# Another written order for the expert part of a one-core attention and expert block, and a ScalarE step for its finished rows

## The chip, the core and the metric

The kernel runs on one core of a Trainium2 chip. The metric is the time of one execution in microseconds (us) on the device. It is measured in several runs, and the median counts. PE is TensorE (PEld its weight loads), DVE is VectorE, ACT is ScalarE, POOL is GpSimd, and SP issues most transfers.

## What is computed

4096 tokens (8 sequences of 512) of width 256 go through causal attention with 16 heads, a residual sum and a layer norm. Then comes a shared gated unit for all tokens and one of 7 expert units for each token, with a hidden width of 704, a second residual sum and a second layer norm.

```python
x = layernorm(x + attention(x))
shared = swiglu(x, sw1, sw2, sw3)              # silu(x @ w1.T) * (x @ w3.T) @ w2.T
probs  = sigmoid(clip(x @ router_w.T + bias))  # 7 experts
p, sel = top_1(probs)
total  = 0.5 + p
y = 0.5 / total * shared + p / total * swiglu(x, ew1[sel], ew2[sel], ew3[sel])
x = layernorm(x + y)
```

## The kernel before

**Stages.** A tile is 128 tokens, so there are 32 tiles (TT). Attention and the first layer norm take the first 478 us of the trace. The rest, called the expert part here, works on 70 tiles (FT): 32 of the tokens in their own order with the shared weights, then 38 (RT) of the tokens sorted by expert, each with the weights of its expert. An expert gets as many tiles as its tokens fill.

**A tile's work on TensorE.** A float32 number is carried as a high part and a low part, and each product is three matmul passes. The rows must stand transposed, so a sorted tile first has two transposes of its input (called xT here; a shared tile has its transposed input already). Then come 12 matmuls for the gate half into PSUM banks 1 and 2 (gate), 12 for the linear half into banks 3 and 4 (lin), six transposes of the product into banks 5 and 6 (hT), and 17 matmuls with the third weight into bank 7 (down).

**The other engines.** After gate, ACT makes the silu. After lin, DVE multiplies both into `f_h` (two instructions; the product). After hT, ACT writes the high part `hh` and DVE the low part `hl` (two instructions). After down, DVE adds the result to what is there already. In the same way ACT makes `xh` and DVE `xl` from the input of a tile. For shared tiles DVE reads that input from SBUF (`arena`), for sorted ones from PSUM (`ps`).

**The order.** It is written out by hand. `ffn_steps` runs steps s, the first four and some others straight, the rest as loops over two steps, and each engine has an `expert(s, ...)` that is one step. On TensorE a step is xT(s), hT(s-2), gate(s-1) and lin(s-1), down(s-2). A tile is finished on DVE at step s = tile + 3. Engines meet through semaphores: `then_inc` raises one when an instruction ends, `wait_ge` waits for a count. Each engine takes its instructions in order.

**Routing.** At step 1 DVE picks the experts (`choose_expert`), at step 2 it works out each token's place (`place_tokens`). POOL then writes the 32 tiles of rows to their sorted places in memory (`rows_in`), loads two experts' weights, splits one expert's weights into parts (`split_set`: two instructions over 128x4352 elements, both reading and writing SBUF), and writes the shared result (`rows_rest`), tile by tile. There is room for two experts' split weights. A later expert is split when the expert two before it has had its last down (`ends`, `y_made`), and after a split the weights of the second next one are loaded.

**Sorted rows.** SP loads a tile's sorted input (`f_x`) and its shared result (`f_rest`), two buffers each. One loop step issues `f_x` of step s and `f_rest` of step s-2. DVE adds the down result into `f_sum`, takes mean and variance (bn_stats, bn_aggr), writes the row minus its mean to `res` (L1027) and keeps the variance in a spare column (L1028).

**Finishing.** After 14, 24, 34, 37 and 38 sorted tiles (CHECKS) ACT takes the square root of the variances kept so far, DVE inverts it and multiplies each tile by it (L1047), and POOL scatters the rows to the output.

```python
# DVE, sorted tiles, before
v.tensor_scalar(row(n), f_sum[1 - par], stats[1 - par][:, 6:7], None, ALU.subtract)                 # L1027
...
for t in range(a, b):
    v.tensor_scalar(res[:, t, 0:D], res[:, t, 0:D], std_all[:, t:t + 1], None, ALU.mult)            # L1047
# POOL, a split
pool.tensor_tensor(w_split[:, at:at + SLOT], src, zeros[:, 0:1].broadcast_to([P, SLOT]), ALU.add)    # L560
pool.tensor_tensor(w_split[:, at + SLOT:at + 2 * SLOT], src, w_split[:, at:at + SLOT].bitcast(F32), ALU.subtract)  # L563
```

Of the kernel before, what the change touches and what calls it, by code (L numbers as in the profile page):

```python
# [5 lines left out]
ALU = mybir.AluOpType  # L6
# [8 lines left out]
P = 128  # L15
# [49 lines left out]
def block_kernel(nc, x, w_qkv, b_qk, b_v, w_o, b_o, w_r, b_r, w_sets, out):  # L65
    with ExitStack() as ctx:
# [88 lines left out]
        f_h = [carve(KI * P) for _ in range(2)]  # L155
# [5 lines left out]
        f_sum = [carve(D) for _ in range(2)]  # L161
# [36 lines left out]
        std_all = sb("std_all", [P, RT])  # L198
        ends = sb("ends", [1, E], I32)
# [74 lines left out]
        counted = sem("counted")  # L274
        ranked = sem("ranked")
        ranks_read = sem("ranks_read")
# [20 lines left out]
        sum_kept = sem("sum_kept")  # L297
# [55 lines left out]
        UP_LAG, DOWN_LAG, SUM_LAG = 1, 2, 3  # L353
        STEADY = 4

        ROUTE_STEP, PLACE_STEP = 1, 2
        CHECKS = (14, 24, 34, 37, RT)

        def ffn_steps(eng, body, check=None):


            def one(s, par, first):
                body(s, par, lambda lag: first - lag < TT)

            def straight(a, b):
                for s in range(a, b):
                    one(s, s % 2, s)

            def loop(a, b):
                if a == b:  # L370
                    return
                kind = STEADY if b <= TT else TT + STEADY
                with eng.Fori(a // 2, b // 2) as i:
                    for par in range(2):
                        one(2 * i + par, par, kind + par)

            straight(0, STEADY)
            loop(STEADY, TT)
            straight(TT, TT + STEADY)
            at, done = TT + STEADY, 0  # L380
            for c in CHECKS[:-2]:
                end = TT + c + SUM_LAG + 1
                loop(at, end)
                if check:
                    check(done, c)
                at, done = end, c
            last = FT // 2 * 2
            loop(at, last)
            after = CHECKS[-2] - CHECKS[-3] - 1
            straight(last, last + after)  # L390
            if check:
                check(done, CHECKS[-2])
            done = CHECKS[-2]
            straight(last + after, FT + SUM_LAG + 1)
            if check:
                check(done, RT)
# [12 lines left out]

        def inside(s, lag):  # L410
            return not isinstance(s, int) or 0 <= s - lag < FT


# [17 lines left out]
        def _(sp):  # L431
# [82 lines left out]
            def expert(s, par, shared):  # L514
                if inside(s, 0) and not shared(0):
                    if isinstance(s, int) and s == TT:
                        for i in range(2):
                            sp.wait_ge(scattered[i], 16 * (TT // 2))

                    wait(sp, fx_turned, s - TT - 1)  # L520
                    sp.dma_start(f_x[par], rows_in[bass.ds((s - TT) * P, P)]).then_inc(fx_loaded[par], 16)
                if inside(s, DOWN_LAG) and not shared(DOWN_LAG):
                    t = s - DOWN_LAG
                    if isinstance(t, int) and t == TT:
                        sp.wait_ge(rest_scattered, 16 * TT)

                    wait(sp, sum_kept, t - TT - 1)
                    sp.dma_start(f_rest[par], rows_rest[bass.ds((t - TT) * P, P)]).then_inc(f_rest_in[par], 16)

            ffn_steps(sp, expert)  # L530
# [4 lines left out]
        def _(pool):  # L535
# [125 lines left out]
            pool.wait_ge(routed, 1)  # L661
# [11 lines left out]
            load_set(2)  # L673
            split_set(1)
# [22 lines left out]
        def _(act):  # L697
# [87 lines left out]
            def expert(s, par, shared):  # L785
                if isinstance(s, int) and s == ROUTE_STEP:
                    act.wait_ge(logits_clipped, 1)
                    act.activation(route[2], route[1], ACT.Sigmoid).then_inc(probs_made, 1)
                if inside(s, 0) and not shared(0):
                    act.wait_ge(fx_turned, s - TT + 1)  # L790
                    act.activation(xh[par], ps[:, 0, 0:D].rearrange("p (k n) -> p k n", k=KD), ACT.Copy  # L791
                                   ).then_inc(fx_high, 1)
                if inside(s, DOWN_LAG):
                    act.wait_ge(h_turned, s - DOWN_LAG + 1)
                    act.activation(hh, h_banks, ACT.Copy).then_inc(h_high, 1)  # L795
                if inside(s, 0) and shared(0):
                    if isinstance(s, int) and s == 0:
                        act.wait_ge(x1T_copied, TT)

                    act.activation(xh[par], x1T[:, bass.ds(s, 1)].rearrange("p o k n -> p (o k) n"), ACT.Copy  # L800
                                   ).then_inc(fx_high, 1)
                if inside(s, UP_LAG):
                    t = s - UP_LAG
                    act.wait_ge(gate_up, t + 1)

                    wait(act, h_made, t)
                    act.activation(f_s.rearrange("p (a n) -> p a n", a=2), ps[:, 1:3, 0:PIECE], ACT.Silu).then_inc(silu_made, 1)  # L807
# [528 lines left out]
```

## Time and profile before

| what | value |
|---|---|
| median of 3 runs | 1063.73 us (1063.03 to 1066.91) |
| span of the profiled execution | 1057.2 us |
| the median run beyond that span | 6.5 us |
| PE busy | 947.8 us (90%) |
| DVE busy | 691.4 us (65%) |
| ACT busy | 469.9 us (44%) |
| POOL busy | 450.6 us (43%) |
| mean granted TensorE clock | 0.956 |

The profile is of one execution of its own; its span runs from the first to the last instruction. A time of that execution other than its span is not listed, so the last 6.5 us are the difference to the median of the runs. Busy times are means over stages that differ: which engine ends a wait has to be read stage by stage.

### The profile page before, as it was taken

The numbers are of one execution on the slowest core, as the hardware profiler recorded it, in microseconds if no ns is written. First come the engines' busy times: TensorE is split into PE (matmuls) and PEld (weight loads), VectorE is DVE, ScalarE is ACT, GpSimd is POOL, SyncE is SP. The second block draws the span as 40 slices with busy tenths as digits, with TensorE's granted clock in tenths as the row PEclk, the third lists the DMA queues.
The fourth block names the chain that finished last, engine by engine and source line by source line (L and its number), as shares of the span: only waits on it lengthen the run. The fifth ranks groups of instructions, "written<-read, shape, count | busy, mean of one in ns | idle before, by whom it ended". The sixth has DMA issues, their size and how long they took to land.

```text
span 1057.2 us, 23994 instructions
## 1 busy us (share of the span) xinstructions
PE 947.8 (90%) x7015; PEld 765.0 (72%) x7016; DVE 691.4 (65%) x1428; ACT 469.9 (44%) x902; POOL 450.6 (43%) x611
## 2 busy tenths in 40 slices
PE   6987989999999998998979999998999959976993
PEld 5875445545455543998979999997988859866993
DVE  5887867777777773886454444446576685777563
ACT  4653457667666667783222222221222224342441
POOL 3454444444434446912667111116243350648304
PEclk9998899999999999998999999999999989997997
DMA  6777373554355351000254000002231321012211
GB/s 206 247 239 213 92 209 105 115 141 123 93 126 133 92 118 52 2 2 30 95 213 139 20 20 20 20 26 66 85 120 34 114 105 34 26 31 89 79 31 56
DMA packets 82132, 99.32 MB, mean 94 GB/s; under 512 B 12461, under 2 KB 77742, under 8 KB 81072
## 3 DMA queue, kind: packets, MB, share of 16 engines
q1 hardware_dynamic: 76048, 68.42, 23.6%
q0 software_dynamic: 6048, 30.45, 7.8%
q8 instruction: 19, 0.31, 0.1%
q14 instruction: 17, 0.14, 0.0%
HBM read 62.70 MB, written 36.51 MB: 94 GB/s over the span
## 4 chain that ended last, share of the span: by engine, by line
PE 68%; issue 10%; DVE 7%; SPq 5%; DMA 5%; POOL 3%; ACT 1%; POOLq 0%; DVEq 0%; ACTq 0%
PE ps L1266 23%; PE ps L1278 11%; PE ps L1186 6%; PE ps L1157 5%; PE ps L1172 5%; PE ps L1251 5%; SPq L469 3%; DVE res L1047 3%; DMA arena<-m_rows 3%; POOL arena L574 2%; PE ps L1120 2%; PE ps L1158 2%; PE ps L1283 2%; PE ps L1135 1%; DMA arena<-rows_in 1%
## 5 line engine op out<-in xcount | busy, mean ns | idle before, releaser
L908 DVE TENSOR_REDUCE negmax<-ps 128x1 f32<-128x384 f32 (+3 forms) x384 | 213.2, 598 | 70.0 <-PE ps L1158 69.4
L1266 PE MATMUL ps<-w_split,xh 128*128 (+1 forms) x1120 | 237.0, 334 | 2.9 <-DVE xl L1013 1.8
L770 ACT ACTIVATE arena<-ps 128x512 f32<-128x512 f32 (+2 forms) x384 | 178.5, 530 | 74.3 <-PE ps L1172 72.6
L1266 PEld LDWEIGHTS ps<-w_split,xh 128*128 128x128 f32 x1120 | 189.9, 194 | 5.2 <-issue 5.2
L1278 PE MATMUL ps<-w_split,hh 128*128 (+1 forms) x700 | 134.0, 290 | 33.9 <-DVE hh L1022 33.9
L1157 PE MATMUL ps<-arena 96*128 96x384 bf16 (+3 forms) x512 | 144.2, 309 | 6.3 <-issue 5.2
L1172 PE MATMUL ps<-arena 99*128 99x256 bf16 (+3 forms) x512 | 134.0, 304 | 15.5 <-DMA arena<-m_rows 14.9
L1278 PEld LDWEIGHTS ps<-w_split,hh 128*128 128x128 f32 x700 | 115.2, 198 | 35.5 <-issue 27.8
L1266 PE MATMUL ps<-w_split,xl 128*128 (+1 forms) x560 | 137.2, 327 | 0.0
L795 ACT ACTIVATE hh<-ps 128x768 fp32r<-128x768 f32 x70 | 56.9, 812 | 170.3 <-PE ps L1251 170.3
L1158 PE MATMUL ps<-mask_q,ident_bf 128*128 128x128 bf16 x512 | 105.2, 225 | 0.0
L1278 PE MATMUL ps<-w_split,hl 128*128 (+1 forms) x350 | 101.4, 290 | 0.0
L1266 PEld LDWEIGHTS ps<-w_split,xl 128*128 128x128 f32 x560 | 99.8, 192 | 0.0
L1186 PE MATMUL ps<-arena 128*32 128x512 f32 (+3 forms) x1024 | 96.1, 448 | 1.3 <-POOL arena L631 1.3
L1157 PEld LDWEIGHTS ps<-arena 96*128 96x128 bf16 x512 | 50.1, 99 | 50.5 <-DVE negmax L908 30.7
L678 POOL DMA_INDIRECT rows_rest<-res,pos x32 | 30.8, 962 | 124.8 <-DVE res L997 121.7
L791 ACT ACTIVATE xh<-ps 128x256 fp32r<-128x256 f32 x38 | 14.6, 384 | 155.6 <-PE ps L1243 155.6
L807 ACT ACTIVATE arena<-ps 128x704 f32<-128x704 f32 x70 | 53.2, 760 | 66.0 <-PE ps L1266 65.9
L631 POOL TENSOR_SCALAR_AFFINE_SELECT arena<-arena 128x512 f32<-128x512 f32 x128 | 81.2, 635 | 0.0
L1172 PEld LDWEIGHTS ps<-arena 99*128 99x128 bf16 x512 | 45.2, 99 | 47.6 <-DMA arena<-m_rows 17.7
L1251 PE MATMUL ps<-ident,arena 128*128 128x128 f32 x420 | 62.3, 287 | 14.2 <-DVE arena L1038 13.1
L629 POOL TENSOR_TENSOR idle<-zeros 128x1 f32<-128x1 f32 x128 | 24.7, 193 | 116.9 <-ACT arena L770 111.0
(164 smaller groups left out, 1763.6 us busy)
## 6 DMA issues: line engine op xcount, KB each, us to landing
arena<-qk_parts SPq DMA_DIRECT2D x384, 64.0 KB, 2.8
raw<-in_w_sets POOLq DMA_DIRECT2D x7, 2176.0 KB, 9.1
qk_parts<-arena SPq DMA_DIRECT2D x32, 384.0 KB, 2.6
arena<-in_x SPq DMA_DIRECT2D x16, 512.0 KB, 5.3
rows_rest<-template SPq DMA_DIRECT2D x8, 645.0 KB, 6.2
rows_in<-template SPq DMA_DIRECT2D x8, 640.0 KB, 3.4
arena<-rows_rest SPq DMA_DIRECT2D x38, 129.0 KB, 2.1
arena<-rows_in SPq DMA_DIRECT2D x38, 128.0 KB, 2.1
```

The costliest lines, as they stand in the source:

```text
L631: pool.affine_select(diagonal, diagonal, [[0, QH], [1, P]], ALU.is_ge, 0.0, 0, -1).then_inc(masked, 1)
L770: act.activation(probs[j][:, h:h + n], ps[:, 3 + t[1] % SLOTS, 0:n * w].rearrange("p (h n) -> p h n", h=n), ACT.Exp, scale=SCALE).then_inc ...
L795: act.activation(hh, h_banks, ACT.Copy).then_inc(h_high, 1)
L807: act.activation(f_s.rearrange("p (a n) -> p a n", a=2), ps[:, 1:3, 0:PIECE], ACT.Silu).then_inc(silu_made, 1)
L908: v.tensor_reduce(nm[:, h:h + n, i:i + 1], ps[:, t[1] % SLOTS, 0:n * w].rearrange("p (h n) -> p h n", h=n), AX_X, ALU.max, negate=True).th ...
L1157: pe.matmul(dst, q_st[q][0:SR, h0 + a, i * P:w], k_st[q][0:SR, h0 + a, 0:w], start=True, stop=False)
L1158: mm = pe.matmul(dst[:, i * P:w], ident_bf[:], mask_q[:], start=False, stop=True)
L1172: mm = pe.matmul(ps[:, 3 + t[1] % SLOTS, a * w:(a + 1) * w], k_st[q][0:SM, h0 + a, j * P:(j + 1) * P], q_st[q][0:SM, h0 + a, j * P:S], sta ...
L1186: mm = pe.matmul(ps[32 * h:32 * h + 32, 6, j * P:S], v_ext[q % 2][:, j, h], probs[j][:, h], start=j == 0, stop=j == NT - 1)
L1251: mm = pe.transpose(ps[:, 5 + k // 4, k % 4 * P:(k % 4 + 1) * P], f_h[par][:, k * P:(k + 1) * P], ident[:])
L1266: mm = pe.matmul(ps[:, bank + a, 0:PIECE], xp[:, k], w_split[:, bass.ds(at + low + k * UP + half * I + a * PIECE, PIECE)], start=k == 0 an ...
L1278: mm = pe.matmul(ps[:, 7, 0:D], hp[:, k], w_split[:, bass.ds(at + low + UPW + k * D, D)], start=k == 0 and i == 0, stop=False)
```

## The change

The loops of the expert part are gone: all steps are written out straight. On TensorE a step is now gate(s), xT(s+1), down(s-2), hT(s-1), lin(s), and a tile is finished on DVE at step s = tile + 2. The other engines follow that order. `f_h` has one buffer, the summed row goes straight to `res`, and means and variances of all sorted tiles are kept in `mv`. At a check ACT takes the root, DVE inverts it and makes a shift (minus mean times inverse), and in the following steps ACT writes row times inverse plus shift, three tiles a step (`finals`). The checks stand at 14, 24, 33, 36 and 38. SP runs four `f_x` loads ahead. The routing is spread over steps 1 to 3: counting tokens at step 1, their places at step 2, the experts of the tiles at step 3; both counts and ranks are in bank 0.

```diff
-            def expert(s, par, shared):            # PE
-                if inside(s, 0) and not shared(0):
-                    pe.wait_ge(fx_loaded[par], 8 * (s - TT - par) + 16)
-                    wait(pe, fx_low, s)
-                    for k in range(KD):
-                        mm = pe.transpose(ps[:, 0, k * P:(k + 1) * P], f_x[par][:, k * P:(k + 1) * P], ident[:])
...
-                if inside(s, DOWN_LAG):
-                    t = s - DOWN_LAG
-                    pe.wait_ge(h_made, t + 1)
...
+            for s in FFN_STEPS:
+                if inside(s):
...
+                    pe.wait_ge(fx_low, s + 1)
+
+                    wait(pe, silu_made, s)
+                    up(s, 0, 1, gate_up)
+                if TT <= s + 1 < FT:
+                    n = s + 1 - TT
+                    pe.wait_ge(fx_loaded[n % 2], 16 * (n // 2 + 1))
+                    for k in range(KD):
+                        mm = pe.transpose(ps[:, 0, k * P:(k + 1) * P], f_x[n % 2][:, k * P:(k + 1) * P], ident[:])
+                    mm.then_inc(fx_turned, 1)
+                if inside(s - Y_LAG):
+                    down(s - Y_LAG)
+                if s == 1:
                     rank_tokens()
...
+                if inside(s - 1):
+                    pe.wait_ge(h_made, s)
                     for k in range(KI):
...
+                if inside(s):
+                    up(s, 1, 3, lin_up)
...
-                    v.tensor_scalar(row(n), f_sum[1 - par], stats[1 - par][:, 6:7], None, ALU.subtract)
...
-                for t in range(a, b):
-                    v.tensor_scalar(res[:, t, 0:D], res[:, t, 0:D], std_all[:, t:t + 1], None, ALU.mult).then_inc(normed, 1)
...
+            low_x(0)
+            for s in FFN_STEPS:
+                if s == 1:
                     choose_expert()
...
+                if inside(s - 1):
+                    product(s - 1)
+                if inside(s + 1):
+                    low_x(s + 1)
+                if s == 1:
+                    count_tokens()
+                if s == 2:
                     place_tokens()
...
+                if s == 3:
+                    place_tiles()
+                if inside(s - Y_LAG):
+                    add_up(s - Y_LAG)
+                if inside(s - 1):
+                    low_h(s - 1)
+                if inside(s - Y_LAG) and s - Y_LAG >= TT:
+                    spread(s - Y_LAG)
+                if (c := checked(s)):
...
+                    v.wait_ge(rstds_made, c)
+                    v.scalar_tensor_tensor(shift_all[:, a:b], mv[:, a:b, 0], -1.0, std_all[:, a:b], ALU.mult, ALU.mult
+                                           ).then_inc(shifts_made, 1)
...
+                for n in finals(s):
+                    act.wait_ge(shifts_made, next(c for c, b in enumerate(CHECKS) if n < b))
+                    act.activation(res[:, n, 0:D], res[:, n, 0:D], ACT.Identity, scale=std_all[:, n:n + 1],
+                                   bias=shift_all[:, n:n + 1]).then_inc(normed, 1)
...
+            for n in range(RT):
+                wait(sp, rest_read, n - 1)
+                sp.dma_start(f_rest[n % 2], rows_rest[n * P:(n + 1) * P]).then_inc(f_rest_in[n % 2], 16)
+                if n + AHEAD < RT:
+                    load_x(n + AHEAD)
```

In the rows below a line's name ends in what it waits for, and `x5` counts equal rows that follow each other. On PE, before, in a step of the sorted tiles, this stands from the last two matmuls of down(s-3) on: xT(s) (L1243), hT(s-2) (L1251), and the loading of the expert's number (L1233) ahead of gate(s-1).

```order
L1282 MATMUL ps<-w_split,hh 128x256
L1283 ISA
L1283 MATMUL ps<-w_split,hh 128x256
L52 REGISTER_ALU [waits fx_loaded1]
L1243 MATMUL ps<-ident,arena 128x128 [waits fx_low]
L1243 MATMUL ps<-ident,arena 128x128
L1251 MATMUL ps<-ident,arena 128x128 [waits h_low,h_made]
L1251 MATMUL ps<-ident,arena 128x128 x5
L1233 ISA
L1233 TENSOR_LOAD tile_expert
```

On PE, now, at the same place: the end of down(s-2) (L1228, L1229), hT(s-1) (L1260), and the first matmuls of lin(s) (L1213).

```order
L1228 MATMUL ps<-w_split,hh 128x256
L1229 ISA
L1229 MATMUL ps<-w_split,hh 128x256
L1260 MATMUL ps<-ident,arena 128x128 [waits h_made]
L1260 MATMUL ps<-ident,arena 128x128 x5
L1213 ISA
L1213 MATMUL ps<-w_split,xh_70 128x352
```

Before hT, which waits for the product, TensorE now has gate(s), xT and down(s-2) since the lin that the product needs; before it had down and xT. xT has moved to between gate and down.

On DVE, before, a step of the sorted tiles from `xl` (L1013) on, which follows the sum (L1005): bn_stats (L1016), `hl` and `hh` (L1021, L1022), bn_aggr (L1024), then the two that write to `res` (ISA and REGISTER_ALU rows set registers).

```order
L1013 TENSOR_TENSOR xl_72<-ps,xh_70 128x256 [waits fx_high]
L1016 BN_STATS stats<-arena 128x6 [waits y_read]
L1017 REGISTER_ALU
L1021 TENSOR_TENSOR hl<-ps,hh 128x640 [waits h_high,sum_stats]
L1022 TENSOR_TENSOR hh<-ps,hh 64x128
L1024 BN_AGGR stats<-stats 128x2
L1027 ISA [waits sum_var]
L1027 TENSOR_SCALAR res<-arena,stats 128x256
L1028 ISA
L1028 TENSOR_SCALAR res<-stats 128x1
```

On DVE, now, the step of the first check: from the sum (L997) to the first product (L973) of the next step.

```order
L997 SCALAR_TENSOR_TENSOR res<-ps,arena 128x256 [waits f_rest_in0,y_made]
L999 COPY res<-arena 128x1
L1001 BN_STATS stats<-res 128x6 [waits y_read]
L980 TENSOR_TENSOR hl<-ps,hh 128x640 [waits h_high]
L981 TENSOR_TENSOR hh<-ps,hh 64x128
L1006 BN_AGGR mv<-stats 128x2 [waits sum_stats]
L1032 RECIPROCAL std_all<-std_all 128x14 [waits stds_made]
L1034 SCALAR_TENSOR_TENSOR shift_all<-mv,std_all 128x14 [waits rstds_made]
L973 TENSOR_TENSOR arena<-arena,ps 128x64 [waits h_turned,silu_made,lin_up]
```

The subtraction L1027 and, at a check, the multiplications L1047 are gone from DVE; a small one with two SBUF inputs (L1034) has come at five steps, and the small copy of the rows' places (L1007, now L999) has stayed.

## Rows read from the trace of the kernel before

**Rows 1.** Head of the page.

```profile
span 1057.2 us, 23994 instructions
```

**Rows 2.** Chain that ended last, in order of time: start us, us, what.

```profile
478.46 6.37 PE ps L1266 x24
...
497.00 3.81 PE ps L1266 x24
...
503.02 0.81 PE ps L1251 x6
...
973.47 3.88 PE ps L1266 x24
...
980.59 3.88 PE ps L1266 x24
...
1036.23 0.82 PE ps L1251 x6
```

**Rows 3.** Two stretches: us, busy us of each engine, PEclk, DMA share, GB/s.

```profile
430.00:460.00 30.00, 30.00 (x265) 29.43 (x263) 26.75 (x112) 24.70 (x76) 23.65 (x8) 1.00 0.01 2
570.00:700.00 130.00, 130.00 (x897) 125.08 (x896) 56.22 (x114) 35.67 (x57) 22.74 (x24) 1.00 0.08 30
```

**Rows 4.** Timeline, 843 to 853: start us, us, engine, line, op, operands.

```profile
843.72 7.43 POOL L560 TENSOR_TENSOR w_split<-raw,zeros 128x4352 fp32r<-128x4352 f32 x1
...
844.30 0.42 DVE L1013 TENSOR_TENSOR xl<-ps,xh 128x256 fp32r<-128x256 f32 x1
...
846.94 4.37 DVE L1027 TENSOR_SCALAR res<-arena,stats 128x256 f32 x1
...
851.23 9.46 POOL L563 TENSOR_TENSOR w_split<-raw,w_split 128x4352 fp32r<-128x4352 f32 x1
...
852.60 11.66 DVE L1047 TENSOR_SCALAR res<-res,std_all 128x256 f32<-128x256 f32 x14
```

**Rows 5.** The copy of L1007: ns min/median/max.

```profile
L1007 DVE COPY res<-arena x38: 138/144/147, 724.4 to 1043.7; 128x1 int32 x34, 128x1 int32<-128x1 int32 x4
```

**Rows 6.** Timeline, 536 to 547, POOL and DVE.

```profile
536.38 1.14 POOL L552 DMA_DIRECT2D raw<-in_w_sets  x2
...
545.10 7.44 POOL L560 TENSOR_TENSOR w_split<-raw,zeros 128x4352 fp32r<-128x4352 f32 x1 [7.58 <-DMA raw<-in_w_sets]
546.09 6.73 DVE L1013 TENSOR_TENSOR xl<-arena,xh 128x256 fp32r<-128x256 f32 x1 [1.32 <-ACT xh L800]
```

**Rows 7.** Timeline, 478 to 493: the routing on DVE, the first scatter on POOL.

```profile
478.52 0.39 DVE L937 TENSOR_REDUCE arena<-arena 128x32 f32<-128x224 f32 x1 [0.21 <-ACT arena L788]
...
482.07 0.22 DVE L949 TENSOR_TENSOR res<-arena 128x32 f32<-128x32 f32 x1
...
488.00 1.13 DVE L966 TENSOR_TENSOR stats<-stats 128x1 f32<-128x1 f32 x6
...
491.03 0.18 DVE L973 CAST pos<-arena 128x32 uint32<-128x32 f32 x1
...
492.58 1.06 POOL L670 DMA_INDIRECT rows_in<-res,pos  x1 [38.85 <-DVE tile_expert L977]
```

**Rows 8.** Page part 5, two ACT groups: busy us, mean ns, idle before.

```profile
L795 ACT ACTIVATE hh<-ps 128x768 fp32r<-128x768 f32 x70 | 56.9, 812 | 170.3 <-PE ps L1251 170.3
...
L807 ACT ACTIVATE arena<-ps 128x704 f32<-128x704 f32 x70 | 53.2, 760 | 66.0 <-PE ps L1266 65.9
```

**Rows 9.** Transfers after 480 us: from issue to landing, median us.

```profile
rows_in<-res,pos POOLq DMA_INDIRECT x32, 2.4
```

**Rows 10.** Timeline of POOL: a later split's small first instruction.

```profile
808.94 0.19 POOL L686 TENSOR_TENSOR idle<-zeros 128x1 f32<-128x1 f32 x1 [29.91 <-PE ps L1283]
```

**Rows 11.** Loads of `f_x` (L521).

```profile
DMA to landing us min/median/max: 1.9/2.1/12.4
```

**Rows 12.** Chain in the first layer norm: two transposes between matmul groups.

```profile
438.89 0.22 PE ps L1127 x2
```

**Rows 13.** ACT Identity with scale and bias over 128x256, from the timeline.

```profile
474.83 0.59 ACT L746 ACTIVATE res<-arena,shift,rstd 128x256 f32<-128x256 f32 x1
```

More of the change, by code:

```diff
@@ L154, in block_kernel @@
         f_s = carve(I)
-        f_h = [carve(KI * P) for _ in range(2)]
+        f_h = carve(KI * P)
+        carve(KI * P)
         x1T_at = place[0]
@@ L352, in block_kernel, with inside, finals, checked @@
         FT = TT + RT
[L353 to L396, printed above, removed]
+        Y_LAG = 2
+        CHECKS = (0, 14, 24, 33, 36, RT)
+        FINALS = 3
+        def inside(t):
+            return 0 <= t < FT
+        def finals(s):
+            for a, b in zip(CHECKS, CHECKS[1:]):
+                first = TT + b + Y_LAG + 1
+                for n in range(a, b):
+                    if first + (n - a) // FINALS == s:
+                        yield n
+        def checked(s):
+            for a, b in zip(CHECKS, CHECKS[1:]):
+                if s == TT + b + Y_LAG:
+                    return a, b
+            return None
+        FFN_STEPS = range(FT + Y_LAG + 3)
         def batches(eng, turn, project):
@@ L511, in _, with load_x @@
             stacks(B - 1)
-            def expert(s, par, shared):
-                if inside(s, 0) and not shared(0):
[L516 to L522, printed above, removed]
-                    t = s - DOWN_LAG
[L524 to L530, printed above, removed]
+            for i in range(2):
+                sp.wait_ge(scattered[i], 16 * (TT // 2))
+            def load_x(n):
+                wait(sp, fx_turned, n - 1)
+                sp.dma_start(f_x[n % 2], rows_in[n * P:(n + 1) * P]).then_inc(fx_loaded[n % 2], 16)
+            AHEAD = 4
+            for n in range(AHEAD):
+                load_x(n)
+            sp.wait_ge(rest_scattered, 16 * TT)
+            for n in range(RT):
[3 more added lines that the diff above has]
+                    load_x(n + AHEAD)
             sp.wait_ge(out_scattered, 16 * RT)
@@ new lines, in down @@
+            def down(t):
+                pe.wait_ge(h_low, t + 1)
+                wait(pe, y_read, t)
+                for k in range(KI - 1):
+                    for i, (hp, low) in enumerate(((hh, 0), (hh, SLOT), (hl, 0))):
+                        pe.matmul(ps[:, 7, 0:D], hp[:, k], w_split[:, bass.ds(at[t] + low + UPW + k * D, D)],
+                                  start=k == 0 and i == 0, stop=False)
+                k = KI - 1
+                pe.matmul(ps[:, 7, 0:D], hh[:, k], w_split[:, bass.ds(at[t] + UPW + k * D, D)], start=False, stop=False)
+                pe.matmul(ps[:, 7, 0:D], hh[0:LAST, k], w_split[0:LAST, bass.ds(at[t] + SLOT + UPW + k * D, D)],
+                          start=False, stop=True).then_inc(y_made, 1)
@@ L1287, in _ @@
-            ffn_steps(pe, expert)
+                if inside(s):
+                    up(s, 1, 3, lin_up)
 def kernel(**inputs):
```

245 lines of the change are left out of this document (101 added, 144 removed).

## The prediction

> **What bounds the kernel now.** I read the span first [rows 1], then the chain of waits in order of time, then a table of stretches, then the timeline where the chain leaves TensorE. From the first gate at 478.46 to the last hT at 1036.23 the chain is almost all TensorE [rows 2]. A shared tile's period is read from it: gate and lin 3.81, then to the next hT 503.02 - 497.00 - 3.81 = 2.21 for down, and 0.81 for hT, 6.83 in all. A sorted tile's is 980.59 - 973.47 = 7.12; the 0.29 more is xT. In such stretches TensorE waits for nothing: it is busy 130.00 of 130 us, at a granted clock of 1.00 (2.4 GHz) [rows 3]. So the new order can't shorten a tile that runs undisturbed; the matmuls are the same. What it can take away is waiting, and that can be counted. From hT of tile 2 (503.02) to hT of tile 69 (1036.23) are 533.2 us [rows 2]. Without waits the 67 tiles between would take 29 x 6.83 + 38 x 7.12 = 468.6. So **64.6 us are waits**.
>
> The timeline tells what they are. At 846.94 DVE's subtraction L1027 takes 4.37 us and ends when POOL's split instruction ends (843.72 + 7.43 = 851.15). The 14 multiplications L1047 start at 852.60, inside the second split instruction, and take 11.66 us, most of it until 860.69 [rows 4]. Both read one SBUF tensor and write SBUF. An `xl` that reads PSUM runs in its 0.42 us inside the same split [rows 4], and the small copy L1007 never took over 147 ns in 38 [rows 5]. A shared tile's `xl`, which reads two SBUF tensors, took 6.73 us behind the first split instruction of 545.10 [rows 6]. DVE is in order, so what stands behind a held instruction (`hl`, the product) is late, and down or hT waits.
>
> **What the change removes.** L1027 and L1047 leave DVE. With them goes every hold of the sorted tiles. I take all 64.6 us out and put back what stays or comes new.
>
> **The start: +0.6.** Gate(0) and lin(0) take 6.37 us as before, to 484.85 [rows 2]. `xl` of tile 1 now stands ahead of `choose_expert` and follows ACT's silu of tile 0, so choosing begins at about 483.6 and not at 478.52; it takes 3.8 us [rows 7]. The places take 3.2 us (488.00 to 491.21) [rows 7], now behind `xl`(3) in step 2: walking gate(1), ranks, hT(0), lin(1), gate(2) and the silu of 0.76 [rows 8] forward, they are done at about 498.7, 7.5 later than before. Then DVE stands in add_up(0), which waits for the first scatter, 1.06 us of POOL [rows 7] and 2.4 to landing [rows 9]: until about 502.2. Behind it `hl`(1) ends at 503.3, where down(1) would have started at 500.4. So hT(3) comes at about 512.3. Before, it came at 503.02 + 6.83 = 509.85, but now one gate more (1.9) has been done by then: 512.3 - 1.9 - 509.85 = 0.6. An estimate from these rows; bounds -2 and +4.
>
> **The shared `xl` and the first split: +5.5.** This hold stays, since `xl` of a shared tile still reads two SBUF tensors. In the new order `xl`(s+1) is ready to run 3.1 us after gate(s) starts (gate 1.9, silu 0.76, high part 0.4) and is needed at 6.83, so 3.3 us of hold are free. First weights are loaded 43.8 us after the first scatter (492.58 to 536.38) and the split comes 8.7 us after that [rows 6, 7], now at 498.7 + 52.5 = 551.2. Gate(10) starts at about 549.2, so `xl`(11) comes at 552.3 and is held to 558.6: 6.3, of which 3.0 show. The delayed next one comes at 562.2 and is held by the second instruction (9.46 [rows 4]) to 568.1: 5.9, of which 2.6 show. Over all phases of the two the sum lies between 0.1 and 6.8, and TensorE runs slower for a while after a pause (the 24 matmuls at 478.46 take 6.37, those at 497.00 take 3.81 [rows 2]). I take 5.5, between 0 and 9.
>
> **The shift at the first check: +2.0.** The new DVE instruction L1034 reads two SBUF tensors, as the held `xl` did; no row shows this operation beside a split. The first check falls in step 48. In the trace a split starts at 843.72, behind down of tile 46, counted along the chain; that down is now in step 48 too. The split starts 4.6 us after gate(48) and its first instruction ends at 12.1; the shift, ready at 8, would wait till then. The product of tile 48 stands behind it and ends at 13.4, and hT(48) would have started at 7.12 + 4.4 = 11.5. Below: 0, if it isn't held. Above: held like the old ones, at two checks, 5.
> The Trainium skill, page "SBUF — State Buffer", section "Who interferes with whom", says that a DVE instruction in a two-port mode, or with two SBUF inputs beside a GpSimd one that reads SBUF, waits for the whole other instruction. Rows 4 and 6 agree (4.37 and 6.73 us, each to the end of the split's instruction); by that rule the 2.0 stand, without it the sum is 2.0 lower. The same section counts plain copies among the instructions that can be held; rows 5 don't show it for this one.
>
> **Splits that come late: +0.6.** Gate of an expert's first tile waits for its split. A split takes 17.2 us from the down that frees its buffer. Down(s-2) now ends 4.4 us after gate(s), and an expert of four tiles leaves 3 x 7.12 - 4.4 = 17.0. The splits that start at 808.94 and 843.72 [rows 4, 10] are 34.8 apart, four tiles and some 6 us of waits, and one more pair like it follows. About 0.3 us each. Above: 3, if a wait in between moves TensorE less than POOL.
>
> **xT between gate and down: 0.** Two transposes between matmul groups take 0.22 [rows 12], against 0.29 for xT now. Bounds -0.07 and +0.1 a tile, so -2.7 and +4 for 38.
>
> **ACT's new work: 0 on the path.** Three finished rows are 3 x 0.59 [rows 13] a step; with silu 0.76, `hh` 0.81 [rows 8] and 0.4 they make 3.7 of 7.12 us, and they stand behind `hh`, ahead of a silu that has gate's 1.9 us to spare. Without that cover it would be 38 x 0.59 = 22.
>
> **SP's loads: 0.** `f_x`(n+4) is issued behind xT(n+2), two steps before its use, nearly 14 us; `f_rest` has 13. The slowest landing of `f_x` was 12.4 [rows 11]; before it had one step. Above: 5.
>
> **The end: +0.4.** After the last hT two Identity of 0.59 [rows 13] and a shift take the place of three short DVE instructions. Bounds 0 and 1.
>
> **Sum.** 1057.2 - 64.6 + 0.6 + 5.5 + 2.0 + 0.6 + 0.4 = 1001.7 us of span. The median of the runs is 6.5 above the profiled span (1063.73 - 1057.2), so **1008.2 us**, 5.2% less.
>
> **The rivals.** (1) *Rows come late.* Weights of 2.2 MB are loaded after each split, and rows that queue behind them land late [rows 11]. If that reaches 3 us beyond the 14 of lead at six loads, 18 come back: 1026. Against it: 12.4 is the worst of 38. (2) *The hold moves.* If the copy L999 is held as L1027 was, `hl` behind it is late at six splits. It comes 5.0 us into a step and has 2.6 to spare, so each split costs 5 to 8: 30 to 48 us, 1038 to 1056. Rows 5 speak against it. (3) *Slower: straight code.* The loops kept two steps of code; now 70 steps come from memory one by one, and TensorE could run out of instructions. It decides from 55.5 / 70 = 0.8 us a step on, 11% of a tile; at 1.0 a step it is 1008.2 + 70 = 1078. Against it: the first layer norm is straight code too, and TensorE is busy 30.00 of 30 us there, with 265 matmuls, 8.8 a us, when a sorted tile has 49 in 7.12, 6.9 [rows 3]. But few transfers run in that stretch.
>
> **How the numbers follow.** I give the forecast (1002 to 1017) 0.77, late rows 0.12, the moved hold 0.06 (half of it within 0.5% of before), straight code 0.05 (0.04 slower, 0.01 the same). A measurement here can tell about 0.5% from no change, 1058.4 to 1069.0. So faster 0.77 + 0.12 + 0.03 = 0.92, same 0.04, slower 0.04. The range is 1002 to 1024: below, the shift and most of the first split's hold cost nothing; above, the upper bounds of several terms come together or most of rival 1. It leaves out about 0.2.
>
> **What would show it.** Right: hT follows hT by 6.83 and 7.12 through the sorted part, the splits included; no DVE instruction of a sorted tile over 1 us but L1034 once; hT(69) near 981. Two long `xl` near 552 and 562. Wrong: a long L999; TensorE waiting on `f_x` or `f_rest`; periods over 7.3 with no engine named, which would be code or xT.

## The result

The changed kernel takes **1005.58 us** (median of 4 runs, 1005.24 to 1013.12), the kernel before 1063.38 beside it (4 runs, 1061.34 to 1066.91). The ratio is 0.9472, 95% interval 0.9435 to 0.9508. The forecast was 1008.2, with a range of 1002 to 1024.

The profiled execution has a span of 1003.5 us and a time of its own of 1005.59, so 2.1 us lie outside the span. Head of its page and busy times of the engines:

```profile
span 1003.5 us, 22687 instructions
...
PE 933.7 (93%) x7015; PEld 752.4 (75%) x7015; DVE 611.5 (61%) x1318; ACT 460.9 (46%) x922; POOL 449.6 (45%) x611
```

Now the chain that ended last, in pieces that answer to [rows 2] (start us, us, what; L1213 is gate and lin, L1224 down, L1260 hT):

```profile
481.36 3.87 PE ps L1213 x12
...
505.92 2.53 PE ps L1224 x15
...
509.17 1.47 PE ps L1260 x6
...
516.80 0.81 PE ps L1260 x6
...
981.35 0.82 PE ps L1260 x6
```

From the first gate to the last hT are 981.35 - 481.36 = 500.0 us; before they were 557.8 [rows 2]. So that stretch became 57.8 shorter, and the span 53.7 (1057.2 to 1003.5): the first gate came 2.9 later, behind attention code that the change doesn't touch, and the end behind the last hT grew from 21.0 to 22.2 (-57.8 + 2.9 + 1.2 = -53.7).

How TensorE fares in two stretches of the expert part (us, busy us of PE, PEld, DVE, ACT, POOL, then PEclk, DMA share, GB/s):

```profile
570.00:700.00 130.00, 129.13 (x888) 123.91 (x888) 61.90 (x114) 34.92 (x57) 33.16 (x31) 1.00 0.14 48
700.00:800.00 100.00, 100.00 (x694) 96.07 (x693) 49.74 (x117) 26.41 (x43) 43.34 (x12) 1.00 0.26 85
```

The same hundred microseconds of the kernel before:

```profile
700.00:800.00 100.00, 92.14 (x597) 87.31 (x596) 61.59 (x119) 23.45 (x36) 38.08 (x10) 0.95 0.23 77
```

Before, 597 matmul instructions were done there, 7.9 us were waited and the clock fell to 0.95 of 2.4 GHz; now 694, with no wait, at 1.00. POOL splits as much as ever. What is left of TensorE's waits between 481 and 982 us, and below it the same list of the kernel before (from 478 to 1040; engine, line, whom it waited for, us in all, times, longest):

```profile
PE ps L1224 <- DVE hh L981: 2.9, 2, 2.6
PE ps L1213 <- DVE xl L966: 2.1, 2, 1.2
PE ps L1260 <- DVE arena L974: 1.7, 1, 1.7
PE ps L1213 <- POOL w_split L540: 1.2, 2, 0.6
...
```

```profile
PE ps L1278 <- DVE hh L1022: 33.9, 6, 15.7
PE ps L1251 <- DVE arena L1038: 13.1, 8, 5.1
...
```

Each line left belongs to a term of the forecast: the start (down waits for `hh`, 2.6 of the 2.9), `xl` at the first split, hT behind the shift, and gate behind a late split. Only the `xl` line needs a second reading. Of its 2.1 us the larger part is gate(0), which waits for its own `xl` and waited as long in the kernel before; the first split has 0.87:

```profile
481.36 1.51 PE L1213 MATMUL ps<-w_split,xh 128*128 128x352 f32 x4 [1.22 <-DVE xl L966]
...
575.06 0.91 PE L1213 MATMUL ps<-w_split,xh 128*128 128x352 f32 x4 [0.87 <-DVE xl L966]
```

### The profile page after: what moved, and what is told of

Same layout as the page of the kernel before. It is cut to its first block, busy times and chain, and to the rows that moved or that the text cites. A ratio compares the mean times of both kernels' runs of the same rounds, so it can differ in the third digit from the quotient of the medians.

```text
span 1003.5 us, 22687 instructions
## 1 busy us (share of the span) xinstructions
PE 933.7 (93%) x7015; PEld 752.4 (75%) x7015; DVE 611.5 (61%) x1318; ACT 460.9 (46%) x922; POOL 449.6 (45%) x611
## 4 chain that ended last, share of the span: by engine, by line
PE 70%; issue 9%; POOL 6%; SPq 5%; DMA 4%; DVE 3%; ACT 2%; POOLq 0%; ACTq 0%; DVEq 0%
PE ps L1213 23%; PE ps L1224 11%; PE ps L1172 7%; PE ps L1143 6%; PE ps L1158 6%; PE ps L1260 5%; SPq L446 4%; DMA arena<-m_rows 3%; POOL arena L551 2%; PE ps L1144 2%; PE ps L1106 2%; PE ps L1229 2%; POOL w_split L540 2%; POOL w_split L537 1%; PE ps L1121 1%
## 5 line engine op out<-in xcount | busy, mean ns | idle before, releaser
L1213 PE MATMUL ps<-w_split,xh 128*128 (+1 forms) x1120 | 232.4, 329 | 3.6 <-DVE xl L966 2.1
L1213 PEld LDWEIGHTS ps<-w_split,xh 128*128 128x128 f32 x1120 | 185.4, 190 | 4.8 <-issue 3.6
L1224 PE MATMUL ps<-w_split,hh 128*128 (+1 forms) x700 | 133.0, 289 | 5.0 <-DVE hh L981 5.0
L1213 PE MATMUL ps<-w_split,xl 128*128 (+1 forms) x560 | 135.6, 323 | 0.0
L1224 PEld LDWEIGHTS ps<-w_split,hh 128*128 128x128 f32 x700 | 110.3, 192 | 5.8 <-issue 2.9
L1224 PE MATMUL ps<-w_split,hl 128*128 (+1 forms) x350 | 99.6, 285 | 0.0
L1213 PEld LDWEIGHTS ps<-w_split,xl 128*128 128x128 f32 x560 | 98.4, 189 | 0.0
L980 DVE TENSOR_TENSOR hl<-ps,hh 128x640 fp32r<-128x640 f32 x70 | 57.7, 824 | 59.2 <-ACT hh L773 59.2
L606 POOL TENSOR_TENSOR idle<-zeros 128x1 f32<-128x1 f32 x128 | 24.7, 193 | 119.2 <-ACT arena L749 113.4
L1224 PEld LDWEIGHTS ps<-w_split,hl 128*128 128x128 f32 x350 | 67.5, 193 | 0.0
```

The costliest lines, as they stand in the source:

```text
L980: v.tensor_tensor(hl[:, 0:k], h_banks[:, 0:k], hh[:, 0:k].bitcast(F32), ALU.subtract)
L1213: mm = pe.matmul(ps[:, bank + a, 0:PIECE], xp[:, k], w_split[:, bass.ds(at[t] + low + k * UP + half * I + a * PIECE, PIECE)], start=k == 0 ...
L1224: pe.matmul(ps[:, 7, 0:D], hp[:, k], w_split[:, bass.ds(at[t] + low + UPW + k * D, D)], start=k == 0 and i == 0, stop=False)
```

## The experiments

Theory 1 is that of the prediction: the time lay in DVE instructions that POOL's split holds (they end only when its instruction ends), and moving the subtraction and the scaling away frees it. Theory 2 is that the new order of steps does it, by giving each wait more cover. Every kernel was timed against the kernel before, E1 to E4 together (it took 1062.54 us there, 7 runs).

**E1. The new code in the old order.** All of the change stays but the order of PE, ACT and DVE within a step; the routing on DVE goes back to steps 1 and 2 with it.

```diff
-        Y_LAG = 2
+        Y_LAG = 3
...
-                    up(s, 0, 1, gate_up)
...
+                    up(t, 0, 1, gate_up)
+                    wait(pe, h_made, t)
+                    up(t, 1, 3, lin_up)
+                if inside(s - 2):
+                    down(s - 2)
```

> The changed kernel with TensorE, ACT and DVE back in the old order (xT, hT(s-2), gate, lin, down; a tile finished at tile + 3), all else as changed: means kept, ACT finishing rows, straight code. Theory 1 (the gain is the end of DVE instructions held by POOL's splits): 1008 to 1015 us, with the 8 us hold of the shared xl at the first split and up to 4 us at the first check back, and sorted periods of 7.12. Theory 2 (the gain is the longer cover ahead of hT that the new order gives): over 1040.

It took 1007.36 us (1002.88 to 1012.78), ratio 0.9483 (0.9435 to 0.9530). Theory 2 falls: the old order without the held instructions is as fast as the new, as far as such intervals can tell (some 6 us). From the first gate to the last hT the two profiles give 502.1 us and 500.0. The sorted tiles follow each other by 7.12 us, those of the new order by 7.05 and 7.13 in turn.

The orders pay in different places. At the first split hT comes 6.8 us late in E1 and 1.2 in the changed kernel. But the shift at the first check, 1.56 us long in E1, delays no tile there, and no gate waits for a split. E1's list of waits has no line for the product or for POOL:

```profile
PE ps L1228 <- DVE hh L982: 9.7, 4, 3.7
PE ps L1217 <- DVE xl L967: 1.2, 1, 1.2
...
```

**E2. The scaling back on DVE.** Order and routing stay as changed.

```diff
-                for n in finals(s):                                  # ACT
...
-                    act.activation(res[:, n, 0:D], res[:, n, 0:D], ACT.Identity, scale=std_all[:, n:n + 1],
-                                   bias=shift_all[:, n:n + 1]).then_inc(normed, 1)
...
+                for n in finals(s):                                  # DVE
...
+                    v.tensor_scalar(res[:, n, 0:D], res[:, n, 0:D], std_all[:, n:n + 1], shift_all[:, n:n + 1],
+                                    ALU.mult, ALU.add).then_inc(normed, 1)
```

> The changed kernel, but DVE finishes the rows (res times std_all plus shift_all, one tensor_scalar a tile, three tiles a step) and ACT doesn't. Theory 1: these instructions are held in the two splits that fall into finishing steps (split 5 and split 7), each twice for some 5 us beyond the 3 that are free: 1012 to 1028 us, and tensor_scalars of 3 to 9 us there. Theory 2: 1005 to 1007.

**E3. The subtraction back on DVE,** the scaling left on ACT.

```diff
+                v.wait_ge(sum_stats2, n + 1)
+                v.tensor_scalar(res[:, n, 0:D], res[:, n, 0:D], mv[:, n, 0:1], None, ALU.subtract)
...
-                                   bias=shift_all[:, n:n + 1]).then_inc(normed, 1)
+                                   bias=zeros[:, 0:1]).then_inc(normed, 1)
```

> The changed kernel with the subtraction of the mean back on DVE at every sorted tile, as L1027 was, and ACT then scaling without a shift. Theory 1: it is held at all six splits of the sorted part, 5 to 8 us each: 1035 to 1055 us. Theory 2: 1005 to 1010, as the order is the new one.

E2 took 1026.32 us (1022.11 to 1026.60), ratio 0.9651 (0.9621 to 0.9680); E3 took 1047.15 (1043.77 to 1050.53), ratio 0.9870 (0.9841 to 0.9899). Each instruction that goes back brings its holds back. DVE's groups, of E2 and then of E3 (busy us, mean ns of one):

```profile
L1026 DVE TENSOR_SCALAR res<-res,std_all,shift_all 128x256 f32<-128x256 f32 x38 | 30.3, 850 | 0.0
```

```profile
L1008 DVE TENSOR_SCALAR res<-res,mv 128x256 f32<-128x256 f32 x38 | 62.0, 1631 | 1.4
L1036 DVE SCALAR_TENSOR_TENSOR shift_all<-mv,std_all 128x14 f32<-128x14 f32 x1 | 9.1, 9115 | 0.0
```

Both price an instruction whose shortest instance took 0.38 us (E2) and 0.35 (E3). Against the changed kernel the scaling costs 1026.32 - 1005.58 = 20.7 us and the subtraction 1047.15 - 1005.58 = 41.6, together 62.3. By the intervals of the ratios each is uncertain by some 5 us, so the sum can't be told from the 57.8 won. (The kernel before took 1062.54 and 1063.38 us beside them, so the two medians stand on one scale to 0.1%.)

**E4. The kernel before with hardly any splits.** For experts 2 to 7 only 8 of the 4352 columns are split, so their weights are not made. DVE's instructions are those of the kernel before.

```diff
+                n = SLOT if w < 2 else 8
-                pool.tensor_tensor(w_split[:, at:at + SLOT], src, zeros[:, 0:1].broadcast_to([P, SLOT]), ALU.add
+                pool.tensor_tensor(w_split[:, at:at + n], src[:, 0:n], zeros[:, 0:1].broadcast_to([P, n]), ALU.add
```

> The kernel before, with the splits of experts 2 to 7 cut to 8 of 4352 columns (so those experts' weights are not made; time alone is read). Theory 1: no instruction of DVE is held in the sorted part, and its 56 us of waits from the second split on go: 1003 to 1012 us in the old order. Theory 2: most of the waits stay: over 1050.

It took 1014.00 us (1011.64 to 1015.27), ratio 0.9547 (0.9520 to 0.9574). Subtraction and scaling, both still on DVE, in this kernel:

```profile
L1028 DVE TENSOR_SCALAR res<-arena,stats 128x256 f32 x34 | 12.2, 359 | 5.7 <-DVE stats L1025 1.5
L1048 DVE TENSOR_SCALAR res<-res,std_all 128x256 f32<-128x256 f32 x38 | 10.9, 360 | 0.2
```

They take 359 and 360 ns. In the kernel before, the same two groups took 1204 and 983 ns on the mean:

```profile
L1027 DVE TENSOR_SCALAR res<-arena,stats 128x256 f32 x34 | 40.9, 1204 | 5.7 <-DVE stats L1024 1.5
L1047 DVE TENSOR_SCALAR res<-res,std_all 128x256 f32<-128x256 f32 x38 | 34.7, 983 | 0.2
```

So the splits, not the work itself, made them long. What stays against the changed kernel is in part the experiment's own: with nothing to split, weights are loaded early, and one sorted input took 8.4 us to land behind them. TensorE's list of waits has 5.5 us for it, once. And the split of expert 1 is whole in E4: there hT comes 8.6 us late over two shared tiles, as in the kernel before (8.4).

**E5 to E8 were timed together,** against the kernel before at 1062.84 us (11 runs). E5 is the changed kernel again. E6 moves the first check from 14 to 13 tiles, where no split runs. E7 is E1 with `f_x` three tiles ahead. E8 counts the places one tile earlier, splits each expert from the third on as soon as either part of its buffer is free, and has checks at 15 and 22.

```diff
-        CHECKS = (0, 14, 24, 33, 36, RT)
+        CHECKS = (0, 13, 24, 33, 36, RT)        # E6; E8: (0, 15, 22, 33, 36, RT)
...
-            AHEAD = 4
+            AHEAD = 3                            # E7
...
-                pool.wait_ge(y_made, done)
-                pool.tensor_tensor(idle[:], zeros[:, 0:1], zeros[:, 0:1], ALU.add)
-                split_set(w)
...
+                for part, (sem_, a, n) in enumerate(((lin_up, 0, UPW), (y_made, UPW, DNW))):     # E8
...
+                    pool.wait_ge(sem_, done)
...
```

> The changed kernel once more, as the measure for the others on this chip: 1005 us; from the first gate to the last hT 500 us in the profile.

> The changed kernel with the first check at 13 tiles and not at 14, so that the shift falls between two splits. If the 4.12 us of that instruction are a hold by POOL's split: it takes about 0.2 us, the periods of tiles 48 and 49 fall from 8.87 and 7.63 to 7.09, and 2.3 us of time go: 1003. If the instruction is long by itself at its first use: 4 us again, no change.

> The kernel of the first experiment (old order, new finishing) with three loads of f_x ahead, which is the order of loads that the kernel before had: the fourth f_x stands behind the first f_rest, which waits for the last scatter. If that order of loads costs time of its own, which the held instructions hid in the kernel before: TensorE waits some 5 to 7 us at tiles 33 and 34, and 1012 to 1015 us. If not: 1007 as with four.

> The changed kernel with three places mended: the tokens' places worked out one step earlier on DVE; the splits from expert 3 on cut in two, the gate and lin part as soon as the lin of the last tile that needs the buffer is done, the down part after its down; checks at 15 and 22 tiles, so that no shift falls into a split. Expected: 2.5 us at the start, 1.9 of late splits and 2.3 of the held shift go, 998 to 1000 us, and from the first gate to the last hT 493 us. If the waits of these places only move, 1003 to 1006.

E5: 1007.97 us (6 runs, 1004.78 to 1011.32), ratio 0.9482 (0.9451 to 0.9512). The waits on `xl` are 3.8 us there and 2.1 in the first profile. Without the 1.22 of gate(0) that is 2.55 against 0.87 at the first split: the same code meets it in another phase each time. E6: 1004.75 (1001.91 to 1011.62), ratio 0.9456 (0.9420 to 0.9492). The time alone can't tell 3 us from none, but its profile can. The shift has the same five instances, and none is held:

```profile
L1034 DVE SCALAR_TENSOR_TENSOR shift_all<-mv,std_all x5: 161/170/174, 823.0 to 988.7; 128x13 f32<-128x13 f32 x1, 128x11 f32<-128x11 f32 x1, 128x9 f32<-128x9 f32 x1, 128x3 f32<-128x3 f32 x1
```

E7: 1008.39 (1005.34 to 1012.31), ratio 0.9485 (0.9454 to 0.9516). So the order of the loads costs nothing that can be told: the 5 to 7 us that it might have cost didn't come, and neither sorted tile 1 nor 2 waits in its profile. E8: 1006.65 (1004.37 to 1008.24), ratio 0.9476 (0.9446 to 0.9507). This was a miss: 998 to 1000 us were expected, and 493 from gate(0) to hT(69). That stretch is 496.7 us. The start, the shift and the late splits gave 7.3 us, and no gate waits for a split. But two shared `xl` are held by the first split: gate waits 2.15 and 1.01 us for them, and hT comes 5.3 late there and not 1.2. And the end behind hT(69) takes 24.7 us and not 22.2. With 11 tiles between the second and the third check, the rows come in a lump, and POOL's scatters stand one behind the other. The end of its chain:

```profile
985.68 0.97 POOL out_rows L680
...
988.24 0.97 POOL out_rows L680
...
992.07 0.97 POOL out_rows L680
```

**E9 to E11: the splits cut in pieces,** timed together against the kernel before at 1061.98 us (9 runs). If a hold lasts as long as the POOL instruction, shorter ones must help even the kernel before. E9 is that kernel, E10 the changed one; each half of a split is eight instructions of 544 columns. E11 is E8's earlier places and early parts, also in pieces, with the checks of the changed kernel.

```diff
-                pool.tensor_tensor(w_split[:, at:at + SLOT], src, zeros[:, 0:1].broadcast_to([P, SLOT]), ALU.add
-                                   ).then_inc(split_step, 1)
+                n = SLOT // 8
+                for c in range(8):
+                    ins = pool.tensor_tensor(w_split[:, at + c * n:at + (c + 1) * n], src[:, c * n:(c + 1) * n],
+                                             zeros[:, 0:1].broadcast_to([P, n]), ALU.add)
+                ins.then_inc(split_step, 1)
...
```

> The kernel before, with the split of an expert's weights on GpSimd issued in sixteen instructions (eight of 544 columns for each half) in place of two of 4352. The same columns are split, and VectorE's instructions are the same. Theory 1 (a VectorE instruction that reads two operands from SBUF waits until the GpSimd instruction under way has ended): no single hold is longer than one piece, about 1.2 us (9.5 us / 8), so the subtraction's groups of 2.3 us lose most of their holds, and the kernel takes 1012 to 1035 us, the upper end if the lumps of ten and fourteen scalings behind a check are still held one piece at a time. Theory 2 (what counts is how much GpSimd work there is, however it is cut): the holds are as before and the time is 1060 +-3. If theory 1 holds, the mean of the subtraction and of the scaling by the routing weight (1.7 us and more before) fall towards their unheld 0.36 us.

> The changed kernel with the same sixteen-piece split. Theory 1: the one long shift behind the first check (4.12 us) falls to at most 1.4 us, and the multiplication of the shared part at the first split (1.7 to 4.6 us) to at most 1.4 us, which gives back 2 to 6 us; fourteen more instructions for each split make the splits some 1 to 2 us longer, which the late splits show as up to 3 us more of TensorE waits. Sum: 1000 to 1005. Theory 2: no change but for the longer splits, 1006 to 1010.

> The changed kernel with the split in pieces, the places counted one tile earlier, the split of an expert from the third on taken as soon as the part it overwrites was last read (gate part, then down part), and the checks at tiles 14, 24, 33, 36 and 38, so that GpSimd gets rows and stores at the end as they come. If what is left in the changed kernel is late splits, the hold of the shift and the waits at the start, then all of these fall: 491 to 493 us from the first gate matmul to the last transpose, and 997 to 1001 in all. If the end grows instead, as it did when the checks were at tiles 15 and 22, the time is 1004 or more with the stretch before it just as short.

E9 took **1015.92 us** (1014.00 to 1017.32), ratio 0.9566 (0.9550 to 0.9582): four fifths of the gain by an edit of POOL's loop alone. Subtraction, POOL's pieces, and the fourteen scalings of the first check, from the groups and the timeline of E9:

```profile
L1032 DVE TENSOR_SCALAR res<-arena,stats 128x256 f32 x34 | 19.3, 566 | 5.7 <-DVE stats L1029 1.5
```

```profile
817.21 8.60 POOL L562 TENSOR_TENSOR w_split<-raw,zeros 128x544 fp32r<-128x544 f32 x8
825.88 10.75 POOL L567 TENSOR_TENSOR w_split<-raw,w_split 128x544 fp32r<-128x544 f32 x8
```

```profile
823.11 14.47 DVE L1052 TENSOR_SCALAR res<-res,std_all 128x256 f32<-128x256 f32 x14
```

The subtraction fell from 1204 to 566 ns. (It and the scaling read one SBUF tensor and one value a row, where the theory on record says two operands; the shared `xl` and the shift read two tensors. All four were held.) But the lump of fourteen takes 14.47 us, 1.03 each and longer than the 11.66 of [rows 4]. In the kernel before the long instruction holds the first scaling for 8.24 us, and the other thirteen run free behind it in 0.34 to 0.35 each. In E9 pieces hold one scaling after another: ten in turn take 1.18 to 1.52. That lump and one of ten are the two pauses left in E9, where hT follows hT by 20.57 and 11.47 us in place of 7.12. It is these that a move to ACT still pays for.

E10 took 1008.05 us (1005.65 to 1010.43), ratio 0.9498 (0.9481 to 0.9515), no better than the changed kernel whole. My sum of 1000 to 1005 was wrong, and the time alone would fit theory 2 (1006 to 1010). The profile tells the two apart: the shift takes 0.93 us and the first split delays no tile, as theory 1 has it. What was sized wrong is the longer split, at up to 3 us more of waits. A split is 1.2 us longer in each half, and gate waits for it:

```profile
809.72 1.14 PE L1218 MATMUL ps<-w_split,xh 128*128 x4 [2.61 <-POOL w_split L544]
```

That happens twice. The waits are 2.61 and 2.57 us, 4.0 more in all than in the changed kernel, and each time hT comes 4.4 late: 8.8 lost against 1.9 there, for 3.5 won. E10 is still 7.9 us below E9, where the lumps have stayed on DVE.

E11 took **997.92 us** (995.59 to 1000.26), ratio 0.9391 (0.9371 to 0.9412), the fastest here. Its stretches:

```profile
570.00:700.00 130.00, 130.00 (x897) 125.04 (x896) 57.87 (x114) 35.71 (x58) 31.05 (x33) 1.00 0.14 49
700.00:960.00 260.00, 260.00 (x1798) 249.87 (x1797) 135.92 (x328) 87.08 (x142) 144.37 (x137) 1.00 0.26 84
```

No wait is left from 570 to 960 us. From gate(0) to hT(69) it is 492.1 us, 7.9 less than in the changed kernel: 2.5 at the start, 1.2 at the first split, 2.3 at the shift, 1.9 at the late splits. The end is 22.2 with the checks where they were.

## Why the prediction was right, point by point

The price of each step is read from the starts of hT in the timeline, tile by tile, against the undisturbed period.

**The waits, -64.6.** Right, and the largest part of the sum. DVE's sorted tiles have no instruction over 1 us but the shift. What I counted as waits was 64.6 us beyond the undisturbed periods. The two large lines of TensorE's list above hold 43.7 of it (47.0, less 1.0 ahead of tile 2 and 2.3 behind the last hT), smaller waits 2.5. So waiting itself is less than the name says. The other 18.4, by difference, is time that tiles lost beyond the waits; the granted clock shows part of it (0.95 from 700 to 800 us). Of the 64.6, 8.4 lie at the first split, among shared tiles. E4 and E9 show the cause without any of the change: the splits' length alone. E2 and E3 show that both moved instructions carried it.

**The start, +0.6.** The wait was right, its price too low: 2.2. Counted from gate(0), the places were to be done at 20.2 us, `hl`(1) at 24.8. They came at 20.1 and 24.5, as DVE's rows show (`pos`, then the sum that waits for the first scatter, then `hl`):

```profile
501.27 0.18 DVE L954 CAST pos<-arena 128x32 uint32<-128x32 f32 x1
504.34 0.49 DVE L988 SCALAR_TENSOR_TENSOR res<-ps,share,res 128x256 f32<-128x256 f32 x1 [2.89 <-DMA rows_in<-res,pos]
504.74 0.82 DVE L980 TENSOR_TENSOR hl<-ps,hh 128x640 fp32r<-128x640 f32 x1
505.57 0.29 DVE L981 TENSOR_TENSOR hh<-ps,hh 64x128 fp32r<-64x128 f32 x1
```

Down(1) then took 3.25 and not 2.21 (505.92 to hT at 509.17), and hT 1.47 and not 0.81. I had priced the pause and not the slower TensorE behind it. The stretch that holds the pause and the one after it:

```profile
503.00:506.00 3.00, 0.37 (x3) 0.09 (x2) 1.62 (x4) 0.00 (x0) 2.15 (x3) 1.00 0.28 93
506.00:512.00 6.00, 6.00 (x33) 5.55 (x33) 3.25 (x9) 1.88 (x3) 2.92 (x4) 0.72 0.21 76
```

**The shared `xl` at the first split, +5.5.** The mechanism held, and the size was 1.2 in this execution. The two long `xl` came at 563.58 and 570.40, not near 552 and 562:

```profile
557.57 7.44 POOL L537 TENSOR_TENSOR w_split<-raw,zeros 128x4352 fp32r<-128x4352 f32 x1 [7.83 <-DMA raw<-in_w_sets]
565.09 9.63 POOL L540 TENSOR_TENSOR w_split<-raw,w_split 128x4352 fp32r<-128x4352 f32 x1
```

```profile
563.58 1.72 DVE L966 TENSOR_TENSOR xl<-arena,xh 128x256 fp32r<-128x256 f32 x1 [1.87 <-ACT xh L766]
...
570.40 4.60 DVE L966 TENSOR_TENSOR xl<-arena,xh 128x256 fp32r<-128x256 f32 x1 [1.87 <-ACT xh L766]
```

An `xl` takes 0.42 us by itself, so these are holds of 1.3 and 4.2. With 3.3 us free the first costs nothing and the second leaves 0.9, which is TensorE's wait; hT came 1.2 late. The step that failed is the phase: the split came 3.5 us later than I had it, counted from gate(0). The first scatter was within 0.2 of the walk, and the load took 0.3 longer. The other 3.1 came between: POOL's 32 scatters took 45.9 us from the first start to the last, and 42.9 before. E2, E5 and E6, the same code up to there, paid 4.4, 4.4 and 4.1, and E3 1.2. So one execution can't size this term. The bounds of 0 and 9 were the honest part; a middle of them would have served better than a walk.

**The shift at the first check, +2.0.** Right: 2.3, at the place that was given. DVE's rows, and POOL's:

```profile
827.32 0.24 DVE L1032 RECIPROCAL std_all<-std_all 128x14 f32<-128x14 f32 x1 [0.28 <-ACT std_all L796]
827.59 4.12 DVE L1034 SCALAR_TENSOR_TENSOR shift_all<-mv,std_all 128x14 f32<-128x14 f32 x1
831.74 0.22 DVE L973 TENSOR_TENSOR arena<-arena,ps 128x64 f32<-128x64 f32 x1
```

```profile
824.25 7.43 POOL L537 TENSOR_TENSOR w_split<-raw,zeros 128x4352 fp32r<-128x4352 f32 x1
```

The split ends at 831.68, the shift at 831.71, and the product behind it is late. So is hT(48), 8.87 us behind hT(47), and hT(49) after 7.63 more; undisturbed they follow by 7.05 and 7.13:

```profile
823.94 0.88 PE L1260 MATMUL ps<-ident,arena 128*128 128x128 f32 x6
...
832.81 0.87 PE L1260 MATMUL ps<-ident,arena 128*128 128x128 f32 x6 [1.67 <-DVE arena L974]
...
840.44 0.88 PE L1260 MATMUL ps<-ident,arena 128*128 128x128 f32 x6
```

E6 took the hold away by placing the check one tile earlier.
The Trainium skill, page "SBUF — State Buffer", section "Who interferes with whom", states the rule by which this was foreseen, a second SBUF input against a GpSimd instruction that reads SBUF; these rows agree.

**Late splits, +0.6.** Twice as forecast, three times the price: 1.9. Gate waited 0.6 us each time, and hT came 0.9 and 1.0 late.

**xT, 0.** Undisturbed sorted periods are 7.05 and 7.13 in turn, 7.09 on the mean against 7.12: -1.1 over 38, inside its bounds. **ACT, 0** and **SP, 0.** Right; neither stands in TensorE's list of waits. The slowest of 38 loads of `f_x` landed after 12.6 us, but it was issued at 550.5, some 150 us ahead of its use; of those with 14 us of lead the slowest took 8.2. (The 12.4 of [rows 11] was such an early load too.) **The end, +0.4.** 1.7, above its bound of 1: `hl` of tile 68 keeps down waiting 0.25, as nothing else is left to do, and hT(69) comes 0.5 late; from there to the end it is 1.2 us longer, with ACT's last rows and then three scatters of POOL one behind the other.

**The sum.** -64.6 + 2.2 + 1.2 + 2.3 + 1.9 - 1.1 + 1.7 + 2.9 for the later first gate is -53.5; measured was -53.7. So the sum was right to 2 us through errors of both signs: 4.3 too much at the first split, 4.2 too little at start, end and late splits, 1.1 at xT, and 2.9 for a first gate that stood in no term. The large term was right by its mechanism; that the small ones cancelled this well is luck.

**The 6.5 beyond the span** was no constant of the kernel. Only 2.1 us lie outside the span here. The rest of the 6.5 was most likely that the profiled execution of before took less than its median run: in the runs of that kernel timed beside E1 to E11 some 1.8 us lie outside the span, which makes it 1059.0 and not 1063.73. So the forecast of the median was 2.6 too high although that of the span was 1.8 too low.

**The rivals.** Late rows: no wait on a load. The moved hold: the copy L999 was never held, 38 times:

```profile
L999 DVE COPY res<-arena x38: 142/144/145, 724.3 to 988.4; 128x1 int32<-128x1 int32 x38
```

15 of them ran wholly inside a split instruction; one started at 824.45, inside that of 824.25, and took 0.14. Straight code: a tile's period didn't grow, and TensorE waited on its own issue once, for 0.3 us. The instruction fetches did grow, from 19 packets to 43, with no wait that shows it.

## What to carry to other kernels

When a cheap DVE instruction shows a mean far above its shortest instance, look at what runs on POOL beside it, and try three remedies in order of effort: cut the POOL instruction, move the DVE one to ACT, or place it where POOL is idle. Count a gain from the undisturbed period of the bound engine, and put back each hold that stays, with the slower clock behind a pause. A reordering that goes with such a move should be timed alone: here it was worth nothing that can be told, and two short loops in place of two instructions on POOL gave four fifths of the whole (E9). The remedies don't add up: in the changed kernel the same loops gave nothing (E10), and E11, the fastest, has earlier places and earlier splits beside them.

## What the runs showed of the hardware that was not expected

- **Pieces can be worse for a lump.** Fourteen scalings took 11.66 us beside two long split instructions [rows 4] and 14.47 beside sixteen short ones (E9). A single instruction gains from pieces: the shift took 4.12 us, and 0.93 in E10.
- **The price of a pause is not its length.** In the changed kernel TensorE waited 0.63 us (gate, 812.32) and 1.67 (hT, 832.81); its granted clock stayed 1.00 in the stretches behind (812 to 820, 832 to 840), and hT came 0.9 and 2.3 late; what made the 0.3 and 0.6 beyond the waits isn't shown. After 2.61 (E10) it was 0.65 from 809 to 813 us and 0.92 from 813 to 817, and hT came 4.4 late. These are means over the stretch between the two levels of 1.2 and 2.4 GHz:

```profile
809.00:813.00 4.00, 3.28 (x12) 3.23 (x13) 0.00 (x0) 0.00 (x0) 1.08 (x2) 0.65 0.50 152
813.00:817.00 4.00, 4.00 (x29) 3.73 (x28) 1.37 (x4) 1.29 (x3) 0.00 (x0) 0.92 0.95 406
```

  Length alone doesn't decide it. In E6 a wait of 2.49 us at the start left the clock at 1.00 and made hT 2.8 late, and one of 2.31 at the first split was followed by 0.66 and made it 4.1 late:

```profile
507.00:511.00 4.00, 3.91 (x28) 3.65 (x29) 2.68 (x9) 1.64 (x3) 1.86 (x2) 1.00 0.21 70
576.00:580.00 4.00, 3.96 (x18) 3.96 (x19) 2.42 (x5) 1.03 (x2) 3.08 (x4) 0.66 0.70 218
```

- **An `xl` that reads one operand from PSUM was not held.** All 38 of the sorted tiles took 424 to 426 ns in the changed kernel, 12 of them wholly inside a split instruction, while those with both in SBUF took up to 4604.
- **Unchanged code moves by microseconds.** The first gate came between 478.06 and 483.73 us in the profiled executions of these kernels, all with the same attention part.
